# Handing out the first loads of x and W three at a time

**Profile.** One profiled execution on the slowest core, in us unless ns is written; L12 is line 12 of the kernel. 1 busy time (PEld: TensorE's weight loads), 2 busy tenths in 40 slices (PEclk: granted clock), 3 DMA queues, 4 the chain that ended last, 5 costly groups with the idle time before them and its releaser, 6 DMA issues.

```text
span 189.0 us, 2578 instructions; the slowest of 8 cores (186.6 to 189.0 us)
## 1 busy us (share of the span) xinstructions
PE 182.6 (97%) x942; PEld 97.9 (52%) x942; DVE 102.9 (54%) x236; ACT 62.0 (33%) x133; POOL 2.8 (1%) x19
## 2 busy tenths in 40 slices
PE   7699999999999999999999999999999999999993
PEld 2288999964444444444444444444444344444442
DVE  0157999873664553654544545577775931343123
ACT  3157733065433334243333343466544000000000
POOL 0010100000000000000000000000000000000000
PEclk9999999999999999999999999999999999999999
DMA  4999999813787896987794630000000010000000
GB/s 56 214 331 298 297 358 336 297 48 103 313 292 232 311 324 176 341 306 299 232 375 153 204 126 0 0 2 0 3 0 0 0 55 31 28 21 7 28 28 29
DMA packets 9628, 29.55 MB, mean 156 GB/s; under 512 B 1296, under 2 KB 3344, under 8 KB 9616
## 3 DMA queue, kind: packets, MB, share of 16 engines
q1 hardware_dynamic: 9616, 29.40, 46.8%
HBM read 28.34 MB, written 1.05 MB: 155 GB/s over the span
## 4 chain that ended last, share of the span: by engine, by line
PE 76%; issue 14%; DMA 4%; DVE 3%; ACT 1%; SPq 0%; POOLq 0%; POOL 0%; DVEq 0%
PE banks L326 40%; PE banks L350 20%; PE banks L290 4%; DMA w_raw<-W 4%; PE banks L292 4%; PE banks L293 4%; PE banks L261 2%; DVE h L572 1%; PE banks L347 1%; PE banks L310 1%; PE banks L311 1%; PE banks L312 1%; ACT h L719 0%; DVE hf L551 0%; DVE o_sb L598 0%
## 5 line engine op out<-in xcount | busy, mean ns | idle before, releaser
L326 PE MATMUL banks<-y,gu_ring 128*128 128x512 f16 x448 | 97.0, 379 | 0.0
L326 PEld LDWEIGHTS banks<-y,gu_ring 128*128 128x128 f16 x448 | 43.7, 98 | 52.9 <-DVE y L530 1.6
L350 PE MATMUL banks<-h,wd 128*128 128x512 f16 x218 | 47.4, 379 | 0.1
L350 PEld LDWEIGHTS banks<-h,wd 128*128 128x128 f16 x218 | 21.2, 98 | 26.2 <-DVE h L572 0.9
L544 DVE TENSOR_TENSOR up_sum<-banks,low_sums 128x256 f32<-128x256 f32 x28 | 11.9, 424 | 33.1 <-ACT low_sums L707 33.1
L713 ACT ACTIVATE sg<-gate_sum,y_sc 128x256 f32<-128x256 f32 x28 | 14.2, 509 | 21.6 <-DVE gate_sum L538 21.6
L700 ACT COPY low_sums<-banks 128x256 f32<-128x256 f32 x28 | 10.3, 369 | 27.1 <-PE banks L326 27.1
L290 PE MATMUL banks<-xs,w_hi 128*128 128x256 f32 x62 | 18.0, 290 | 0.2
L292 PE MATMUL banks<-xs,w_hi 128*128 128x256 f32 x62 | 17.5, 283 | 0.0
L293 PE MATMUL banks<-xs,w_lo 128*128 128x256 f32 x62 | 17.5, 282 | 0.0
L582 DVE SCALAR_TENSOR_TENSOR o_sb<-banks,h_sc,x_raw 128x256 f32<-128x256 f32 x8 | 3.9, 483 | 21.6 <-PE banks L350 21.6
(11 more groups left out here) (84 smaller groups left out, 81.9 us busy)
## 6 DMA issues: line engine op xcount, KB each, us to landing
gu_ring<-Wgu SPq DMA_DIRECT2D x28, 512.0 KB, 5.5
wd<-Wd SPq DMA_DIRECT2D x8, 896.0 KB, 7.4
w_raw<-W SPq DMA_DIRECT2D x8, 384.0 KB, 11.8
outT<-o_sb SPq DMA_DIRECT2D x8, 128.0 KB, 1.9
x_raw<-xT SPq DMA_DIRECT2D x1, 768.0 KB, 9.7
w_raw<-W SPq DMA_DIRECT2D x4, 128.0 KB, 7.5
w_raw<-W SPq DMA_DIRECT2D x2, 256.0 KB, 8.2
a_raw<-AT SPq DMA_DIRECT2D x2, 256.0 KB, 9.4
```

What stands on the lines that cost most here:

```text
L326: mm = MM(banks[:, gu_bank(m, s), :], w[:, s, k, :], y[:, k].rearrange("p a t -> p (a t)"), start=(k == 0), stop=(k == KC - 1), skip_group ...
L350: mm = MM(bank, wd[:, o, m, :], h[:, m].rearrange("p a t -> p (a t)"), start=(m == ms[0]), stop=(m == ms[-1]))
```

**Timings so far.**

| what | value |
| --- | --- |
| time, median of 3 runs | 191.49 us (190.66 to 191.68) |
| time of the profiled execution | 190.97 us |
| span of the slowest core in it | 189.0 us (all cores: 186.6 to 189.0) |
| TensorE busy | 182.6 us, 97% of the span |
| VectorE, ScalarE busy | 102.9 us, 62.0 us |
| granted TensorE clock | 0.998 to 1.000 on every core |
| all loads and stores through SyncE's queue | 29.40 MB, 46.8% of 16 DMA engines' span |
| x part 0, issue to landing | 6.4 us |
| x part 1, issue to landing | 9.7 us |
| stores of outT (128 KB each), issue to landing | 1.9 us median |

**Task.**

```python
base = jnp.einsum('btd,od->bto', x, W)
logits = jnp.einsum('btd,ed->bte', x, Wr) + bias            # bias: 5.0 at the entry's language
topw, topi = jax.lax.top_k(logits, 2)                       # gates: softmax of topw, placed at topi
h = jnp.einsum('btd,erd->bter', x, A)
y = base + 2.0 * jnp.einsum('bter,bte,eor->bto', h, gates, B)
...
gate = jnp.einsum('bsh,mh->bsm', y, W_gate)                 # m: 3584
up = jnp.einsum('bsh,mh->bsm', y, W_up)
out = x + jnp.einsum('bsm,hm->bsh', silu(gate) * up, W_down)
```

**Change tried.** Only the issue order of SyncE at the start is touched: the loads and their order stay, and waits for earlier landings come between them. W piece 2 is issued once x part 0 has landed, W piece i (3 to 5) once W piece i-3 has landed, and x part 1 once W piece 3 has landed. Everything behind x part 1 (Wr, A, the late pieces of W, B, the gate and up weights) follows it as before, with no new wait of its own.

```diff
             load_x(0)
-            for i in range(5):
+            load_w(0)
+            load_w(1)
+
+            sp.wait_ge(d_x[0], 16)
+            load_w(2)
+            for i in range(3, EARLY):
+                sp.wait_ge(d_w[i - 3], 16)
                 load_w(i)
-            load_w(5)
+            sp.wait_ge(d_w[EARLY - 3], 16)
             load_x(1)
             sp.dma_start(wr_raw[:], WrT).then_inc(d_wr, 16)
```

**Forecast.** The prediction took the kernel, where the change acts, as bound by landings and then by TensorE. Routing would start about 0.6 us earlier: 191.49 - 0.6 = 190.9 us, 8 times in 10 between 189.6 and 192.5 us.

**After the run.** The edit cost 1.9% of the run time.

The changed kernel is slower: 195.32 us (median of 4 runs, from 194.99 us) against 191.1 us for the kernel before (median of 4 runs), a ratio of 1.0193 with a 95% interval of 1.0149 to 1.0238. In some executions, of the kernel before too, a die runs at a lower granted clock (one of these four took 219.31 us), so such executions are left out of the ratios and of the times of the first four experiments, and in the last two, where their chip ran so each time, the cores of the other die, 4 to 7, are compared. In the profiled executions the slowest core's span went from 189.0 to 193.2 us, so these 4.2 us can be looked for in the two traces.

What follows compares the result with a forecast made beforehand.

Steps and rivals of the forecast that it cites:

- W pieces 0 and 1 come earlier: At the start, with three pieces under way, 512 KB has to move, reached near 6.5 us: about 2 us earlier.
- This gain is worth little, since routing also waits for x part 1 and A: Ahead of routing: the two paths are nearly level, as TensorE waits only 0.30 us there, so x part 1's landing matters.
- x part 1 is issued at about 9 us: In SyncE's order: it waits for W piece 3, itself behind W piece 0; issue 9 us instead of 4.04, first bytes 10.5.
- By the time of its first bytes some 400 KB less has moved, and x part 1, Wr and A then take 3.1 to 3.5 us at 370 to 425 GB/s: In the load queue from 10.5 us: 1,312 KB nearly alone, A at about 14.6 us instead of 15.4, routing 0.6 us earlier.
- The other side: At the start: three chained round trips thin the queue, routing 1.2 us late, 192.7 us; slower by over 0.5%: chance 0.25.
- The end moves with the start of routing: From routing to the first gate and up products TensorE hardly stops, so routing 0.6 us earlier ends the kernel 0.6 us earlier.

Runs made afterwards that it cites:

- the first four experiments: Changed kernel with only x part 1 waiting (195.28 us), without that wait (196.19), with x part 1, Wr, A on ScalarE's queue (197.33), with eight warming matmuls (194.64).
- the last two: Kernel before with x part 1, Wr and A on ScalarE's queue (204.06 us), and with x part 1 waiting for x part 0 (201.47 us); before: 200.29 us.

**Why the prediction was wrong.**

It forecast 190.9 us, between 189.6 and 192.5 us, a gain of 0.6 us; the kernel took 195.32 us, 1.93% more than before.

The main cause is that x part 1, and with it Wr, A and the late W pieces that SyncE issues behind it, went out some 5 us later, at 8.4 to 10.6 us in place of 4.0, behind a chain of landings. The DMA engines ran short of work meanwhile: from 6.4 to 12.0 us the slowest core moved 872 KB where it had moved 1,773 KB. Once issued, x part 1 landed only little faster, after 6.0 to 7.3 us on the eight cores in place of 7.2 to 9.7, so routing, which needs x part 1 and A, started at 18.49 us in place of 15.99 on the slowest core. That the late issue alone is enough is shown by a run in which only x part 1 waited, for W piece 3, and all early W went out at once: 195.28 us, ratio 1.0182 (1.0114 to 1.025). That the hold need not be its own wait is shown by the run in which only the wait just ahead of x part 1 was left out: 196.19 us, since SyncE in its order is held by the waits of the W pieces. And where x part 1 waited for x part 0 only, seven of eight cores issued it by 6.8 us and started routing at 13.09 to 14.90 us, no later than before.

Point by point:

- **W pieces 0 and 1 come earlier** (forecast: about 2 us). Right in direction, and in size only on the cores that had been late: the first matmul with a split W piece came 1.6 to 2.1 us earlier on three cores (from 10.12 to 8.01 us on the slowest core of before), and between 1.3 us earlier and 0.2 us later on the other five. The later of the early pieces did not gain: on the slowest cores the first matmul with W piece 4 went from 12.56 to 13.20 us.
- **This gain is worth little, since routing also waits for x part 1 and A.** Right, and all of the gain was lost in that wait: TensorE waited 2.06 us just before routing on the slowest core.
- **x part 1 is issued at about 9 us.** Right: 9.27 us on the slowest core, though the 1.9 us it took for a quiet 128 KB transfer were those of stores, and the load of W piece 3 took 2.34 us.
- **By the time of its first bytes some 400 KB less has moved, and x part 1, Wr and A then take 3.1 to 3.5 us at 370 to 425 GB/s.** This is the step that failed. By 10.4 us 611 KB less had moved, by the sums of the 0.8 us slices, and by 12.0 us 931 KB less. And the slices from 10.4 to 20.0 us show 143 to 310 GB/s, not 370 or more. In the kernel before, the slices of 373 to 425 GB/s were a burst from 8.8 to 12.0 us; from 12.0 to 20.0 us it moved a mean of 287 GB/s and the changed kernel 269. Up to 12 us the rate of the changed kernel was low because little was under way (the DMA engines were busy for 0.33 to 0.83 of the time); from 12 to 18 us they were busy for 0.87 to 0.99 at 226 to 300 GB/s, and why the burst did not come back is open. x part 1 took 7.1 us from issue to landing, the copy of A began at 17.99 us, where the forecast had A at 14.6, and routing started 2.5 us later instead of 0.6 us earlier.
- **The other side was sized at 192.7 us**, with routing 1.2 us late. Its mechanism, a chain of round trips and a thin queue, was the true one, but it got too little weight and too small a size, and it knew of no second loss.
- **The end moves with the start of routing.** Only in part: this put the length of routing, and a wait for late W behind it, at nothing. On three of eight cores of the profiled execution the granted clock fell to 0.50 while routing ran, after waits of 2.06 to 2.97 us, and routing took 5.6 us in place of 3.95; another core waited 2.12 us and kept its clock. The Trainium skill, "TensorE: Matmul & The Clock Gate", section "What's actually happening", has the array at 1.2 GHz when idle and 2.4 GHz when busy. The trace agrees, with granted clocks of 0.50 and 1.00. This loss is the smaller part: a core that kept its clock ended at 192.8 us, after 1.04 us of waiting for late W, against 193.2 us for the slowest; and in the three executions of the changed kernel that took 194.99 to 195.57 us the slowest core ended 0.4, 0.5 and 0.9 us after the slowest of those with a mean clock of 0.998 or more. With warming matmuls ahead of routing, which kept routing at 3.87 to 3.95 us on every core, the kernel still took 194.64 us, ratio 1.0133 (1.0067 to 1.0199).

In the changed kernel SyncE waited for W piece 3 before it issued x part 1, so the 2.34 us from the issue of that 128 KB piece to its landing passed with x part 1 not yet issued. The Trainium skill, "DMA: Bandwidth & Descriptors", section "Rules for kernel authors", advises, to overlap DMA with compute, to issue the DMA early and to wait on its semaphore late, so that the fixed setup cost overlaps. The trace agrees as to the early issue: x part 1 issued at 9.27 us in place of 4.04 went with the 1.93% above.

What stays open: how to keep W early without holding x part 1. With x part 1, Wr and A on ScalarE's queue, beside W pieces 2 to 5 that still waited for landings three back, the kernel took 197.33 us; with that second queue and no waits at all it lost 2.75 us on cores 4 to 7, as W then came later. How much of the loss is the late issue and how much the DMA engines running short is not parted cleanly: with W pieces 2 to 5 handed out, three cores that issued x part 1 at 7.42 to 7.91 us started routing at 16.28 to 17.01 us, and with all early W issued at once three cores that issued it at 7.17 to 7.63 us started at 13.93 to 15.00 us.

**What to carry to other kernels.**

Where one engine issues the loads in order, a wait for a landing holds everything behind it, not the next transfer alone: follow the chain of waits down to the largest transfer behind it, and ask whether what is under way lasts until that one goes out. Do not give a transfer the rate of the best slices of a burst: take the rate from a stretch as long as the load, or the measured time from issue to landing of that very transfer. And if an engine's wait grows by microseconds, look for what its clock does after the wait, and count that too.

**What the runs showed of the hardware.**

x part 0 (256 KB) was issued at 0.73 us on every core in the same program, and the cast that waits for it started at 3.92 to 7.36 us in the kernel before: the cores differ by over 3 us at the very start. The four cores where it came after 6 us ended at 187.6 to 189.0 us, the other four at 186.6 to 188.2 us. A transfer issued earlier on a second engine's queue did not come for free: with the 1.3 MB of x part 1, Wr and A on ScalarE's queue the first W matmul started at 8.1 to 10.8 us, where it had started at 6.8 to 8.9 us (the two traces are from different chips), though W piece 0 was issued as early as before.
